# Mixing the second tile ahead of the first product, with its mixing matrix made on VectorE, and another closing order, in a conditioned feed-forward kernel

## What was changed

VectorE now makes the mixing matrices of the first two tiles, one after the other, before the weight remainders. Both come from one product of sixteen columns, `att_01` (attention of the first eight samples, each tile's eight columns masked to its four samples). GpSimd begins with the third tile, so its semaphore counts are one lower. TensorE mixes the second tile directly behind the first, ahead of the bias products and of any large product; the four filler transposes ahead of the first product are gone, and the transposes of `B_w` go behind the third tile's mix. ScalarE rounds the second mix right behind the weight copies. In the closing, the last tile's core product comes ahead of the previous tile's tail, and VectorE makes the last tile's remainder ahead of the previous tile's addition.

```diff
-WARM = {"start": 9, "condT": 3, "h1": 2, "h2": 4, "att": 2, "ablk": 3, "y0": 4}
+WARM = {"start": 9, "condT": 3, "h1": 2, "h2": 4, "att": 2, "ablk": 3}
...
-        attcol_ps = pq[:, 1, 0:TILES * KC]
-        attcol0_ps = pz[:, 2 * P + TILES:2 * P + TILES + KC]
+        attcol_ps = pq[:, 1, 0:(TILES - 2) * KC]
+        attcol0_ps = pz[:, 2 * P + TILES:2 * P + TILES + 2 * KC]
...
 # GpSimd
-            for j in range(1, ABUFS):
+            for j in range(2, ABUFS):
                 mixing_matrix(0, j)
...
 # TensorE
-            pe.wait_ge(att_ok, 1)
-            pe.matmul(attcol0_ps, sel[0:SPT].rearrange("p s i -> p (s i)"), att[0:SPT, :],
+            pe.wait_ge(att_01_ok, 1)
+            pe.matmul(attcol0_ps, sel[0:2 * SPT].rearrange("p s i -> p (s i)"), att_01[:].rearrange("p t k -> p (t k)"),
                       start=True, stop=True).then_inc(attcol0_ps_ok, 1)
...
-            pe.wait_ge(term0_ok, 1)
+            pe.wait_ge(term0_ok, 2)
...
             mix(0, 0)
+            pe.wait_ge(attcol_ok, 1)
+            mix(0, 1)
...
-            keep_busy(WARM["y0"])
...
                 product(g, j, 0)
-                if first(g, j):
-                    transposes_bw()
...
-                if first(g, j):
-                    mix(0, 1)
                 mix(*ahead(g, j, 2))
+                if first(g, j):
+                    transposes_bw()
...
                 product(*b, 1, 0, DC // 2)
+                core_product(*b)
+                product(*b, 1, DC // 2, DC - 1)
                 tail(*a)
-                core_product(*b)
-                product(*b, 1, DC // 2, DC)
+                product(*b, 1, DC - 1, DC)
                 tail(*b)
...
 # ScalarE
             high_w(2)
             high_w(3)
+            high_yT(0, 1)
...
                 if first(g, j):
-                    high_yT(0, 1)
                     act.wait_ge(wsum_ps, 1)
...
 # VectorE
+            dve.scalar_tensor_tensor(out=att_01[:], in0=cexp[0:2 * SPT].unsqueeze(1).to_broadcast([2 * SPT, 2, KC]),
+                                     scalar=crinv[0:2 * SPT, 0:1],
+                                     in1=tmask[0:2 * SPT, 0:2].unsqueeze(2).to_broadcast([2 * SPT, 2, KC]),
+                                     op0=ALU.mult, op1=ALU.mult).then_inc(att_01_ok, 1)
             dve.tensor_scalar(att[:], cexp[:], crinv[:, 0:1], None, ALU.mult).then_inc(att_ok, 1)
...
-            dve.tensor_tensor(term0[:], kwrep[:], attcol0_ps.unsqueeze(2).to_broadcast([P, KC, CH]),
-                              ALU.mult).then_inc(term0_ok, 1)
-            dve.wait_ge(term0_ok, 1)
-            dve.tensor_reduce(mixed0[:], term0[:].rearrange("p k o -> p o k"), AX_X, ALU.add).then_inc(mixed0_ok, 1)
-            dve.wait_ge(mixed0_ok, 1)
-            dve.tensor_tensor(ablk[:, 0], mixed0[:].unsqueeze(1).to_broadcast([P, SPT, CH]),
-                              bmask[:].unsqueeze(2).to_broadcast([P, SPT, CH]), ALU.mult).then_inc(ablk0_ok, 1)
+            for t in range(2):
+                wait_past(dve, mixed0_ok, t)
+                dve.tensor_tensor(term0[:], kwrep[:], attcol0_ps[:, t * KC:(t + 1) * KC].unsqueeze(2)
+                                  .to_broadcast([P, KC, CH]), ALU.mult).then_inc(term0_ok, 1)
+                dve.wait_ge(term0_ok, t + 1)
+                wait_past(dve, ablk0_ok, t)
+                dve.tensor_reduce(mixed0[:], term0[:].rearrange("p k o -> p o k"), AX_X, ALU.add).then_inc(mixed0_ok, 1)
+                dve.wait_ge(mixed0_ok, t + 1)
+                dve.tensor_tensor(ablk[:, t], mixed0[:].unsqueeze(1).to_broadcast([P, SPT, CH]),
+                                  bmask[:].unsqueeze(2).to_broadcast([P, SPT, CH]), ALU.mult).then_inc(ablk0_ok, 1)
             low_w(0)
...
                 final(*y)
                 low_mT(*a)
+                low_mT(*b)
                 final(*a)
-                low_mT(*b)
                 final(*b)
```

More of the change, by code:

```diff
@@ L83, in adaln_ffn @@
         att = sb("att", [P, KC])
+        att_01 = sb("att_01", [2 * SPT, 2, KC])
         att_s = sb("att_s", [P, SPT, KC])
@@ L181, in adaln_ffn @@
         crinv_ok, att_ok, att_t_ok, att_s_ok = sem("crinv_ok"), sem("att_ok"), sem("att_t_ok"), sem("att_s_ok")
-        attcol0_ps_ok = sem("attcol0_ps_ok")
+        att_01_ok, attcol0_ps_ok = sem("att_01_ok"), sem("attcol0_ps_ok")
         attcol_ps_ok, attcol_ok, attm_ps_ok, attm_ok = (
@@ L349, in mixing_matrix @@
                 flat = term[:].rearrange("p k o -> p (k o)")
-                wait_past(pool, ablk_ok, m - 1)
+                wait_past(pool, ablk_ok, m - 2)
                 wait_past(pool, brow_ok, m - ABUFS)
@@ L354, in mixing_matrix @@
                                    .to_broadcast([P, KC, CH]), ALU.mult).then_inc(term_ok, 1)
-                pool.wait_ge(term_ok, m)
+                pool.wait_ge(term_ok, m - 1)
                 pool.tensor_tensor(flat[:, 0:4 * CH], flat[:, 0:4 * CH], flat[:, 4 * CH:8 * CH],
                                    ALU.add).then_inc(half_ok, 1)
-                pool.wait_ge(half_ok, m)
+                pool.wait_ge(half_ok, m - 1)
                 pool.tensor_tensor(flat[:, 0:2 * CH], flat[:, 0:2 * CH], flat[:, 2 * CH:4 * CH],
                                    ALU.add).then_inc(quarter_ok, 1)
-                pool.wait_ge(quarter_ok, m)
+                pool.wait_ge(quarter_ok, m - 1)
                 pool.tensor_tensor(flat[:, 0:CH], flat[:, 0:CH], flat[:, CH:2 * CH], ALU.add).then_inc(mixed_ok, 1)
-                pool.wait_ge(mixed_ok, m)
+                pool.wait_ge(mixed_ok, m - 1)
                 wait_past(pool, yT_ps, m - ABUFS + 1)
@@ L381, in step @@
                 if real(*ahead(g, j, ABUFS)):
-                    pool.wait_ge(ablk_ok, tile_of(*ahead(g, j, ABUFS)))
+                    pool.wait_ge(ablk_ok, tile_of(*ahead(g, j, ABUFS)) - 1)
                 bias_rows_of(g, j)
@@ L409, in mix @@
                     wait_past(pe, yT_l_ok, t - 1)
-                if first(g, j):
-                    pe.wait_ge(ablk0_ok, 1)
+                if first(g, j) or is_tile(g, j, 1):
+                    pe.wait_ge(ablk0_ok, t + 1)
                 else:
-                    pe.wait_ge(ablk_ok, t)
+                    pe.wait_ge(ablk_ok, t - 1)
                 moving = ablk[:, j % ABUFS].rearrange("p s o -> p (s o)")
@@ L506, in _ @@
             pe.wait_ge(att_t_ok, 1)
-            pe.matmul(attcol_ps, sel[:].rearrange("p s i -> p (s i)"), att_t[:].rearrange("p t k -> p (t k)"),
+            pe.matmul(attcol_ps, sel[:].rearrange("p s i -> p (s i)"), att_t[:, 2:TILES].rearrange("p t k -> p (t k)"),
                       start=True, stop=True).then_inc(attcol_ps_ok, 1)
@@ L551, in step @@
                     core_product(*r)
+                mix(*ahead(g, j, 2))
                 if first(g, j):
-                    mix(0, 1)
-                mix(*ahead(g, j, 2))
+                    transposes_bw()
                 if first(g, j):
@@ L636, in _ @@
             act.wait_ge(attcol_ps_ok, 1)
-            act.activation(attcol[:].rearrange("p t k -> p (t k)"), attcol_ps, ACT.Copy).then_inc(attcol_ok, 1)
+            act.activation(attcol[:, 2:TILES].rearrange("p t k -> p (t k)"), attcol_ps, ACT.Copy).then_inc(attcol_ok, 1)
             act.wait_ge(attm_ps_ok, 1)
```

## The computation

```python
def _L0_cond_ref(x, embedding, W0, b0, W1, b1, W2, b2, weight, bias_k):
    h = gelu(embedding @ W0 + b0); h = gelu(h @ W1 + b1)
    att = softmax(h @ W2 + b2)                               # 128 x 8
    agg_w = einsum('bk,koi->boi', att, weight[..., 0])       # one 32x32 matrix per sample
    agg_b = att @ bias_k
    return einsum('boi,bih->boh', agg_w, x) + agg_b[:, :, None]

def _L0_ffn_ref(x, W_base, b_base, A_w, B_w, router_w, cores):
    result = einsum('bsd,od->bso', x, W_base) + b_base
    ax = einsum('bsd,rd->bsr', x, A_w)                       # r = 16
    probs = softmax(einsum('bsd,ed->bse', x, router_w))      # e = 8
    per_expert = einsum('bsr,erq->bseq', ax, cores)
    mixed = einsum('bseq,bse->bsq', per_expert, probs)
    return result + einsum('bsr,or->bso', mixed, B_w) * 2.0

x = x + _L0_ffn_ref(_L0_cond_ref(x, cond_128, ...), ...)
```

## The kernel as it stood

| what | before |
|---|---|
| time, median of 3 runs | 163.2 us (163.18 to 163.23) |
| the profiled execution's own time | 162.6 us |
| its span in the profile | 160.7 us |
| TensorE (PE) busy | 154.4 us, 96% of the span |
| VectorE (DVE) busy | 89.4 us, 56% |
| GpSimd (POOL) busy | 80.5 us, 50% |
| ScalarE (ACT) busy | 58.9 us, 37% |
| granted TensorE clock, all slices | 0.9 or more of full speed |
| PE's share of the chain that ended last | 90% |

### Profiler output for the unedited kernel

How to read it: one execution, slowest core, us unless ns; L and a number is a source line. 1 busy time by engine, 2 the same in 40 slices (tenths; PEclk the granted TensorE clock), 3 DMA queues, 4 the chain that set the end, 5 groups by cost and what they waited for, 6 DMA issues and landing times.

```text
span 160.7 us, 3852 instructions
## 1 busy us (share of the span) xinstructions
PE 154.4 (96%) x1257; PEld 151.4 (94%) x1257; DVE 89.4 (56%) x257; ACT 58.9 (37%) x184; POOL 80.5 (50%) x204
## 2 busy tenths in 40 slices
PE   6998999999999999999999999999999999999991
PEld 6777999999999999999999999999999999999990
DVE  2687375555566654555556665555555566655562
ACT  1748643232333333322333333333223333333230
POOL 7948878855544455555555454455555552000000
PEclk9999999999999999999999999999999999999999
DMA  3870345443332334433333333344333330111113
GB/s 67 273 266 3 80 142 188 137 131 99 106 122 90 111 131 135 131 131 129 118 98 120 95 104 131 131 131 131 131 121 99 114 114 24 58 65 65 65 66 136
DMA packets 11565, 18.41 MB, mean 115 GB/s; under 512 B 2163, under 2 KB 2931, under 8 KB 11550
## 3 DMA queue, kind: packets, MB, share of 16 engines
q1 hardware_dynamic: 10812, 18.12, 34.1%
q0 software_dynamic: 160, 0.09, 0.3%
q10 hardware_dynamic: 578, 0.01, 0.2%
HBM read 9.77 MB, written 8.39 MB: 113 GB/s over the span
## 4 chain that ended last, share of the span: by engine, by line
PE 90%; DVE 5%; ACT 2%; issue 1%; POOL 0%; DVEq 0%; POOLq 0%; ACTq 0%
PE pm L434 56%; PE px L416 17%; PE pm L455 5%; PE pz L447 4%; PE pz L443 2%; PE pq L463 2%; PE pq L434 1%; DVE WT_l L697 1%; DVE yT_l L697 1%; ACT L630 1%; PE pq L416 1%; DVE mixed L792 0%; ACT yT_h L593 0%; PE pm L531 0%; DVE out_sb L742 0%
## 5 line engine op out<-in xcount | busy, mean ns | idle before, releaser
L434 PE MATMUL pm<-WT_h,yT_h 128*128 128x280 f32 (+1 forms) x248 | 76.4, 308 | 0.3 <-DVE yT_l L697 0.3
L434 PE MATMUL pm<-WT_l,yT_h 128*128 128x280 f32 (+1 forms) x248 | 71.1, 287 | 0.0
L434 PE MATMUL pm<-WT_h,yT_l 128*128 128x280 f32 (+1 forms) x248 | 71.0, 286 | 0.0
L434 PEld LDWEIGHTS pm<-WT_h,yT_h 128*128 128x128 f32 x248 | 47.0, 190 | 0.5 <-issue 0.5
L434 PEld LDWEIGHTS pm<-WT_l,yT_h 128*128 128x128 f32 x248 | 47.1, 190 | 0.0
L434 PEld LDWEIGHTS pm<-WT_h,yT_l 128*128 128x128 f32 x248 | 46.8, 189 | 0.0
L373 POOL CAST tail_s<-bias_rows 3x128 fp32r<-3x128 f32 (+1 forms) x32 | 9.4, 292 | 53.1 <-PE pm L455 52.8
L416 PE MATMUL px<-ablk,x_sb 128*128 128x128 f32 x248 | 32.8, 275 | 0.1
L708 DVE SCALAR_TENSOR_TENSOR small<-wsum_s,aggb_col,pm 128x24 f32<-128x24 f32 x31 | 7.4, 239 | 45.3 <-PE pm L434 45.3
L416 PEld LDWEIGHTS px<-ablk,x_sb 128*128 128x128 f32 x248 | 30.1, 192 | 0.3 <-DVE WT_l L697 0.3
L608 ACT ACTIVATE tail_s<-pz 96x128 fp32r<-96x128 f32 x31 | 8.5, 274 | 46.7 <-PE pz L447 46.7
(11 more groups left out here) (124 smaller groups left out, 146.0 us busy)
## 6 DMA issues: line engine op xcount, KB each, us to landing
x_sb<-in_x_dram SPq DMA_DIRECT2D x32, 256.0 KB, 2.8
out_dram<-out_sb SPq DMA_DIRECT2D x31, 256.0 KB, 2.0
Wb_sb<-in_L_ffn_W_base_dram SPq DMA_DIRECT2D x4, 256.0 KB, 4.5
out_dram<-out_sb SPq DMA_DIRECT2D x2, 128.0 KB, 1.8
W_sb<-in_L_cond_W_dram SPq DMA_DIRECT2D x2, 64.0 KB, 2.6
cond_sb<-in_cond_dram SPq DMA_DIRECT2D x1, 64.0 KB, 2.2
bias_rows<-aggb_hl SPq DMA_DIRECT2D x3, 16.0 KB, 2.3
tail_w<-wsum_hl SPq DMA_DIRECT2D x3, 2.0 KB
```

The costliest lines, as they stand in the source:

```text
L434: last = pe.matmul(pm_of(g, j)[:, half, 0:COLS[half]], s[:, j % YBUFS, k, :], w[:, k, half, 0:COLS[half]], start=(k == 0 and n == 0), stop ...
```

## Expected

The prediction took TensorE to bound the kernel from the second tile's first product, at 20.30 us. It summed 163.2 + 0.37 (head) - 0.45 (closing) = 163.1 us, and predicted 163.05 us, range 162.55 to 163.45.

## Timing with the edit

Change in run time: +0.35%.

| | before | changed |
|---|---|---|
| time, median of 20 runs each | 163.19 us (162.77 to 163.31) | 163.57 us (162.91 to 164.46) |
| ratio to before, 95% interval | | 1.0035 (1.0023 to 1.0047) |
| the profiled execution's own time, its span | 162.6 us, 160.7 us | 162.91 us, 161.1 us |

The ratio puts the loss at about 0.57 us (0.38 to 0.77), worked out on 163.2 us. The profiled execution of the changed kernel is the fastest of its 20, so the two traces show less of a loss than the medians. The page of the changed kernel differs little: TensorE lost four transposes and is as busy as before.

What follows compares the result with a forecast made beforehand.

Steps and rivals of the forecast that it cites:

- That the second matrix delays the first mix: Ahead of the first mix: a second VectorE matrix before the remainders starts that mix about 1.30 us later.
- The head's sum, +0.37 us: Up to the second tile's first product: +1.30 - 0.43 - 0.50 = +0.37 us.
- the fillers' 0.43: TensorE's filler transposes, from 13.35 to 13.78 us, go away and save 0.43 us.
- a wait of about 0.5: TensorE's wait ahead of the low-rank transposes goes: 0.42 us idle, about 0.55 with the drain, counted as 0.50.
- That the steady part has nothing to say: From 20.30 us TensorE runs tiles without a gap; the change acts only ahead of that and on the end.
- The closing, -0.45 us: At the end: VectorE's last addition moves from 157.51 to about 157.05 us, an estimated -0.45 us.
- its slower case: At the end: last two tiles' stores crowd, eating the closing's gain, while the head costs its part; 163.6 us, chance 0.13.

Runs made afterwards that it cites:

- The head alone: The changed kernel with the old closing order put back on TensorE and VectorE; 163.86 us, ratio 1.0059 to the kernel before.
- the closing alone: The kernel before with only the new closing order on TensorE and VectorE; 162.61 us, ratio 0.9986 to the kernel before.

## Looking back

### Why the prediction was wrong: a term that the sum did not have, and a closing half as good

The main cause of the measured 0.57 us: the new head costs more than the new closing brings. The head alone took 163.86 us beside 162.96 (by the ratio 0.96 us more), the closing alone 162.61 (by the ratio 0.23 us less). Two causes of the head's cost are shown by experiment: the second matrix ahead of a read that the first mix waits for, and a place in VectorE's instruction list.

- **That the second matrix delays the first mix: right.** The prediction said that the first mix may not write its bank before VectorE has read it, and that the second matrix goes in front of that read: 1.30 us. The mix moved from 11.38 to 12.62 us. With the read alone moved between the two matrices the kernel took 162.69 us, faster than before (ratio 0.9983), and the way from the first matrix to the second tile's first product fell from 11.44 to 10.45 us.
- **The head's sum, +0.37 us: right in the changed kernel's trace.** 1.30 us less the fillers' 0.43 and a wait of about 0.5 was forecast; the second tile's first product came 0.27 us later in the profile, 0.31 us when counted from VectorE's first matrix. As forecast, the way from the column sums through VectorE to that product stayed as long (2.09 us for 2.10). With the new head alone the same count is 0.62 us, since one of VectorE's steps took 0.3 us longer there.
- **That the steady part has nothing to say: wrong, and this is the step that failed.** The prediction said that the change acts only ahead of the steady part and on the end. VectorE's router sum of the fourteenth tile started 0.36 us late, with no producer late, and TensorE lost 0.24 us there, in each of the four traces with the new head (the changed kernel and three variants of it), and not in the kernel before nor with the new closing alone. Four tiny VectorE instructions added to the kernel before, off every path and with nothing else of the change, brought the same late start (idle 1.92 us for 1.56) and 0.28 us. With eight the late start left that tile and stood behind the loop, at the first remainder of the closing (idle 0.55 us for 0.18); the time, 163.19 us beside 163.18, was not told apart from before. So the change paid for adding four instructions to VectorE's list ahead of a loop. That VectorE waits there for its own code is the reading that fits a place moved by the count; no record ties a load of code to it. The Trainium skill (Runtime: NRT & Kernel Launch, Instruction fetch mechanics) says that an engine's code comes in blocks and that the cost of crossing into the next one is mostly hidden; if the late start is such a crossing, which no run here shows, it was not hidden in this loop (0.24 us of TensorE).
- **The closing, -0.45 us: half of it.** VectorE's order did what was forecast: the last addition came 0.5 us sooner with the closing alone. But the additions that release the last two tiles' stores then began 0.6 us apart for 1.5, and the last two issues took 0.93 us for 0.81 with the closing alone and 1.21 in the changed kernel. With the earlier of these stores left out of the changed kernel they took 0.83 us, and the end came 3.2 us behind the last addition's start for 3.6; the kernel took 163.00 us. The prediction named this crowding as its slower case and left it out of the sum. That case's 163.6 us meets the measured time in part by luck: it had the crowding eat all of the closing's gain, and it had no loss inside the steady part.
- **What stays open.** +0.31 for the head's order, +0.26 for VectorE's place (0.24 at the fourteenth tile and 0.02 eight tiles on) and -0.23 for the closing make +0.34 us; 0.57 was measured (interval 0.38 to 0.77), and the head alone is 0.4 us above its two terms. Three things were seen and not tried alone. VectorE's second matrix overlaps GpSimd's first, and in one trace of four two of VectorE's steps there took twice as long (0.59 and 0.60 us for 0.29 and 0.27), of which the first put 0.3 us on the way to the second tile; in two others a GpSimd step there took 0.59 us for 0.46. VectorE's first matrix began at 9.13 to 9.75 us in the four traces with the new head and at 9.17 to 9.51 us in the four with the old, too few to tell the two apart. And three of the changed kernel's 20 executions had a span of 162.4 to 162.6 us, where none of the kernel before's 52 is above 161.3, and in three others the time stood 2.5 to 2.8 us above the span, where those 52 show about 2.0. The granted clock does not explain the loss: in the executions at clock 1.0 alone, 14 of the changed kernel and 25 of the kernel before, the spans average 161.5 and 160.9 us.

### What to carry to other kernels

Before work is put ahead of something on an engine, list what else in that engine's queue frees a buffer; here moving one short read between the two matrices turned a loss of 0.35% into a gain of 0.17%. When a gain is some tenths of a microsecond, a loop that follows can take it back because its instructions come to lie elsewhere: compare the step times of the two traces tile by tile, behind the loop too, and where an instruction starts late with its input long there, add a few empty instructions ahead of the loop to see whether the late start moves. Two large stores that come closer together at the very end give back part of what the compute engines gained.

### What the runs showed of the hardware that was not expected

- Four one-column memsets on VectorE, 0.1 us of work in an idle stretch at 12.4 us, cost 0.28 us: 64 us later one instruction of a loop started 0.36 us late. With eight the loop was as before, and an instruction behind the loop, 143 us later, started 0.37 us late; over its executions no cost is shown (163.19 us beside 163.18).
- The stretch ahead of VectorE's first matrix varies by 0.6 us from one execution to the next with the same instructions on TensorE: the matrix began at 9.13 to 9.19 us in three traces and at 9.43 to 9.75 us in five, in which TensorE's early products took longer (four transposes of the filler 1.06 us for 0.60 in two of them), with the same granted clock, 1.00, in the records of that stretch. So a start time in the head is compared from the first matrix on, not from the span's start.
